# An eight-core audio tower: values written by narrow products, the quantiser on VectorE, weights in 2 KB rows, and new orders of all engines

**Trace summary.** One profiled execution on the slowest core, in us unless ns is written; L12 is line 12 of the kernel. 1 busy time (PEld: TensorE's weight loads), 2 busy tenths in 40 slices (PEclk: granted clock), 3 DMA queues, 4 the chain that ended last, 5 costly groups with the idle time before them and its releaser, 6 DMA issues.

```text
span 57.4 us, 1402 instructions; the slowest of 8 cores (54.5 to 57.4 us)
## 1 busy us (share of the span) xinstructions
PE 45.9 (80%) x512; PEld 33.8 (59%) x512; DVE 34.8 (61%) x138; ACT 33.1 (58%) x99; POOL 17.1 (30%) x29
## 2 busy tenths in 40 slices
PE   4985259999999999887999999699999975635610
PEld 1313056997897696757897976477677844303200
DVE  1007240940720348999999799999999252368630
ACT  5300061110379349769997996969157899996000
POOL 6807007007999990400000000000059022050000
PEclk9999955556999999999999999999999999999955
DMA  0697999999920012000210100120000000000422
GB/s 0 120 308 82 252 325 322 331 373 321 315 69 20 0 29 61 1 0 0 73 41 23 46 23 0 44 57 1 0 0 0 0 0 11 0 0 33 150 91 91
DMA packets 4450, 5.19 MB, mean 90 GB/s; under 512 B 571, under 2 KB 2908, under 8 KB 4444
## 3 DMA queue, kind: packets, MB, share of 16 engines
q1 hardware_dynamic: 4444, 5.10, 30.4%
HBM read 4.05 MB, written 0.52 MB: 80 GB/s over the span
## 4 chain that ended last, share of the span: by engine, by line
PE 44%; ACT 20%; DVE 17%; issue 7%; DMA 6%; SPq 1%; DVEq 0%
PE ps L630 8%; PE ps L610 6%; DMA X<-in_x 6%; PE ps L646 6%; PE ps L682 5%; PE ps L655 5%; DVE top L509 5%; ACT k L397 4%; PE ps L695 4%; PE ps L705 4%; ACT qf L442 3%; ACT xiT L447 2%; PE ps L720 2%; ACT q_shift L439 2%; DVE z L541 2%
## 5 line engine op out<-in xcount | busy, mean ns | idle before, releaser
L338 POOL TENSOR_TENSOR h2b<-h,bias_rows 128x256 f32<-128x256 f32 x4 | 3.7, 931 | 23.0 <-DVE h L549 23.0
L509 DVE MAX8 top<-s 128x8 f32<-128x63 f32 x64 | 8.7, 209 | 1.5 <-ACT s L409 1.3
L646 PE MATMUL ps<-hnT,wqk 128*128 128x128 f32 x64 | 8.7, 281 | 0.8 <-ACT v_rows L404 0.6
L646 PEld LDWEIGHTS ps<-hnT,wqk 128*128 128x128 f32 x64 | 7.8, 191 | 1.9 <-ACT v_rows L404 0.8
L630 PE MATMUL ps<-cst,xsT 128*128 128x256 f32 x16 | 6.3, 512 | 1.8 <-issue 1.7
L682 PE MATMUL ps<-cst,z 128*128 128x128 f32 x32 | 6.4, 287 | 0.6 <-DVE z L541 0.5
L276 POOL TENSOR_TENSOR X<-X 128x256 f32<-128x256 f32 x6 | 4.3, 722 | 8.0 <-DMA X<-in_x 8.0
L397 ACT ACTIVATE k<-ps,bk_par,cst 128x128 f32<-128x128 f32 x16 | 6.5, 470 | 0.0
L423 ACT ACTIVATE prT<-ps 128x512 f32<-128x512 f32 x8 | 4.7, 614 | 2.3 <-PE ps L684 2.1
L487 DVE SCALAR_TENSOR_TENSOR h<-ps,cst,pos_bias 128x256 f32<-128x256 f32 x4 | 1.9, 483 | 6.8 <-PE ps L630 6.8
L684 PE MATMUL ps<-minus_big,cut 128*128 128x128 bf16 x32 | 5.8, 219 | 0.0
(11 more groups left out here) (67 smaller groups left out, 77.1 us busy)
## 6 DMA issues: line engine op xcount, KB each, us to landing
X<-in_x SPq DMA_DIRECT2D x8, 256.0 KB, 7.0
wqk<-in_w_qk SPq DMA_DIRECT2D x2, 256.0 KB, 7.3
v<-v_rows SPq DMA_DIRECT2D x16, 32.0 KB, 1.9
out<-y SPq DMA_DIRECT2D x4, 128.0 KB, 1.7
cst<-in_w_front SPq DMA_DIRECT2D x1, 325.0 KB, 5.5
wv<-in_w_v SPq DMA_DIRECT2D x1, 256.0 KB, 8.1
wo<-in_w_out SPq DMA_DIRECT2D x1, 256.0 KB, 7.7
tern_i<-in_w_ffn SPq DMA_DIRECT2D x1, 256.0 KB, 7.6
```

Of the source, the lines that this page charges most:

```text
L509: last = nc.vector.max(out=top8[:, t, i, g, :], in_=s[:, t, i, g, 0:N])
L646: last = nc.tensor.matmul(chunks_in_psum("qk", t, c)[:, o, :], wqk[:, c, ci, o, :], hnT[:, t, ci, :], start=(ci == 0), stop=(ci == CH - 1))
```

**Old kernel.**

| what | before |
|---|---|
| time, median of 3 runs (lowest to highest) | 59.01 us (58.97 to 59.46) |
| the profiled execution: its own time | 59.21 us |
| its span on the slowest core (all cores) | 57.4 us (54.5 to 57.4) |
| mean granted TensorE clock, slowest core (all cores) | 0.918 (0.918 to 0.983) |
| TensorE busy | 45.9 us, 80% of the span, 512 instructions |
| VectorE busy | 34.8 us, 61%, 138 instructions |
| ScalarE busy | 33.1 us, 58%, 99 instructions |
| GpSimd busy | 17.1 us, 30%, 29 instructions |
| chain that ended last, by engine | TensorE 44%, ScalarE 20%, VectorE 17%, issue 7%, DMA 6% |

**Computes.**

```python
# x: 64 clips x 250 frames x 256 channels; all float32
h = concat(mean over 4 frames, fourier_features(position, 32)) @ W.T + b     # 63 tokens x 256
# attention on layernorm(h): 16 heads of 16 channels
q, k, v = split(layernorm(h) @ w_qkv + b_qkv)
scores = q @ k.T / 4                                # 63 x 63 for each head
keep the 6 largest scores of each row, the others become -1e9
h = h + (softmax(scores) @ v) @ w_out + b_out
# quantised feed-forward on layernorm(h)
x_int = clip(round(layernorm(h) / scale), -127, 127)
h = h + (x_int * scale) @ (ternary_weight - 1).T + bias
```

**Modification.** The values' product becomes eight products of 64 by 128 per tile, which leave the values of even and odd heads in the upper and lower 64 partitions, and ScalarE copies them straight to `v` in two copies; the buffer `v_rows` and the 16 transfers go. All three `qf` that ScalarE did (`qfa`, with `minus_rq` and `q_shift`) and its three `xiT` (`xia`) are done by VectorE. The token weight is a transfer of its own, ahead of `pos` and the constants; the weights of values, output and feed-forward are laid out by the host in rows of 2 KB per partition, as the token weight is; the value weight is loaded after all of x. The counts of fillers go from 6, 28, 4, 8 to 22, 18, 4, 6, and the lists of all four engines and the PSUM banks are new.

```diff
@@ -31,11 +31,11 @@
 WARM_UP = (8,)
-FILL = (6, 28, 4, 8)
-C_TOK, C_ID, C_INV, C_EVEN, C_ODD, C_COLS = 0, 4 * P, 5 * P, 5 * P + 1, 5 * P + 2, 5 * P + 3
+FILL = (22, 18, 4, 6)
+C_ID, C_INV, C_EVEN, C_ODD, C_COLS, C_ALL = 0, P, P + 1, P + 2, P + 3, 192
...
@@ -58,36 +58,36 @@
     "pool": """
-        frames:0 frames:1 frames:2 frames:21 frames:3 frames:31 tern:0 hb:0 hb:1 hb:2 hb:3 h2b:0 h2b:1 h2b:2
+        frames:0 frames:1 frames:2 frames:21 frames:3 frames:31 hb:0 h2b:0 hb:1 hb:2 h2b:1 tern:0 hb:3 h2b:2
         h2b:3
     "act": """
-        lsc:0 lv1:0 rs1:0 hnT:0 lv1:1 rs1:1 qk:0 qk:01 hnT:1 v:0 lv1:2 s:0 rs1:2 s:01 qk:1 qk:11 hnT:2 lv1:3
-        etop:0 rs1:3 v:1 s:1 s:11 qk:2 ln:0 hnT:3 qk:21 v:2 etop:1 qk:3 s:2 ln:1 s:21 qk:31 pT:0 pT:01 v:3
-        s:3 s:31 pT:1 etop:2 pT:11 oT:0 ln:2 etop:3 oT:1 ln:3 pT:2 pT:21 pT:3 oT:2 lv2:0 pT:31 rq:0 lv2:1
-        qfa:0 rq:1 oT:3 lv2:2 qfa:1 rq:2 xia:0 qfa:2 xia:1 lv2:3 rq:3 xia:2
+        lv1:0 rs1:0 hnT:0 qk:0 qk:01 lv1:1 rs1:1 s:0 hnT:1 s:01 lv1:2 rs1:2 lsc:0 qk:1 qk:11 etop:0 lv1:3
+        hnT:2 rs1:3 s:1 s:11 ln:0 qk:2 qk:21 hnT:3 v:0 etop:1 s:2 s:21 qk:3 qk:31 ln:1 v:1 pT:0 pT:01 etop:2
+        s:3 s:31 v:2 ln:2 oT:0 pT:1 pT:11 v:3 etop:3 oT:1 ln:3 pT:2 pT:21 oT:2 lv2:0 pT:3 rq:0 pT:31 lv2:1
+        rq:1 oT:3 lv2:2 rq:2 lv2:3 rq:3
     """,
     "dve": """
-        frames:01 pos:0 scl:0 h:0 st1:0 mv1:0 frames:11 hn:0 h:1 st1:1 mv1:1 hn:1 h:2 st1:2 mv1:2 max:0 hn:2
-        h:3 max:01 st1:3 ztop:0 mv1:3 cut:0 hn:3 den:0 max:1 max:11 shift:0 ztop:1 cut:1 z:0 den:1 z:01
-        max:2 shift:1 max:21 z:1 cut:2 z:11 ztop:2 max:3 max:31 den:2 ztop:3 cut:3 shift:2 den:3 z:2 shift:3
-        z:21 h2:0 z:3 h2:1 z:31 st2:0 st2:1 mv2:0 mv2:1 h2:2 st2:2 xi:0 mv2:2 xi:1 h2:3 st2:3 mv2:3 xi:2 y:0
-        qf:3 y:1 xi:3 y:2 xiT:3 y:3
+        frames:01 pos:0 h:0 st1:0 mv1:0 frames:11 hn:0 h:1 scl:0 st1:1 mv1:1 h:2 hn:1 st1:2 mv1:2 max:0 h:3
+        max:01 hn:2 st1:3 ztop:0 mv1:3 cut:0 hn:3 den:0 max:1 max:11 shift:0 ztop:1 z:0 cut:1 z:01 den:1
+        max:2 max:21 shift:1 ztop:2 z:1 cut:2 z:11 den:2 max:3 max:31 shift:2 ztop:3 z:2 z:21 den:3 h2:0
+        cut:3 shift:3 st2:0 z:3 z:31 mv2:0 h2:1 st2:1 mv2:1 qf:0 xi:0 h2:2 st2:2 mv2:2 qf:1 xiT:0 xi:1 qf:2
+        h2:3 xi:2 st2:3 xiT:1 mv2:3 xiT:2 y:0 qf:3 xi:3 y:1 xiT:3 y:2 y:3
     """,
     "pe": """
-        warm:0@7 pos:0@0 fill:0@7 tok:0@0<pos:0 tok:01@0 fill:1@7 tok:1@0<tok:0 tok:11@0 fill:2@7 hnT:0@1
-        fill:3@7 qk:0@1 qk:01@0<tok:1 hnT:1@2 tok:2@1<qk:0 v:0@3 tok:21@1 s:0@4 tok:3@1<tok:2 qk:1@3<v:0
-        tok:31@1 qk:11@4<s:0 v:1@1<tok:3 hnT:2@3<qk:1 s:1@4 qk:2@1<v:1 hnT:3@3 qk:21@4<s:1 v:2@1<qk:2 qk:3@3
-        s:2@4 qk:31@1<v:2 pT:0@3<qk:3 pT:01@4<s:2 v:3@1<qk:31 s:3@4<pT:01 pT:1@1<v:3 pT:11@3 pv:0@4<s:3
-        pv:1@3 proj:0@4 proj:1@3 pT:2@1 pT:21@5 pT:3@1<pT:2 pv:2@5 pT:31@1<pT:3 proj:2@5 pv:3@1 xiT:0@5
-        proj:3@1 xiT:1@3 ff:0@1<proj:3 ff:1@3 xiT:2@5 ff:2@5 xiT:3@3 ff:3@3
+        warm:0@5 fill:0@5 tok:0@7 pos:0@2 tok:01@7 fill:1@5 tok:1@7<tok:0 fill:2@5 hnT:0@6 fill:3@5 tok:11@7
+        qk:0@3 qk:01@0 tok:2@1 tok:21@1 s:0@3 tok:3@7<tok:1 hnT:1@0 tok:31@7 qk:1@1 qk:11@4<s:0 v:0@6
+        hnT:2@5 s:1@0 qk:2@4 qk:21@7 hnT:3@1<s:1 v:1@0 s:2@2 qk:3@1 qk:31@6<v:0 pT:0@5<s:2 v:2@7
+        pT:01@6<qk:31 s:3@1 v:3@5<pT:0 pv:0@6 pT:1@4<s:3 pT:11@0 proj:0@6 pv:1@7 pT:2@2 pT:21@0 proj:1@3
+        pv:2@0 pT:3@5 pT:31@2 proj:2@0 pv:3@3<proj:1 xiT:0@0<proj:2 proj:3@4 xiT:1@5 ff:0@6 xiT:2@0 ff:1@4
+        xiT:3@5 ff:2@3 ff:3@1
     """,
-def audio_tower(nc, x, w_pos, w_front, w_qk, w_v, w_out, b_rows, w_ffn, out):
+def audio_tower(nc, x, w_pos, w_tok, consts, w_qk, w_v, w_out, b_rows, w_ffn, out):
     T = x.shape[0]
-    D = w_v.shape[1]
+    D = w_v.shape[1] // 2
     N = 63
...
@@ -293,24 +292,18 @@
             load_chunk(0, 1)
+            sp.dma_start(wtok[:, :, :].rearrange("p c n -> p (c n)"), w_tok).then_inc(tok_w_in, 16)
             sp.dma_start(pos[:, :], w_pos).then_inc(pos_in, 16)
-            sp.dma_start(cst[:, :], w_front).then_inc(consts_in, 16)
+            sp.dma_start(cst[:, :], consts).then_inc(consts_in, 16)
             load(1)
                 sp.dma_start(wqk[:, c].rearrange("p i o n -> p (i o n)"), w_qk[c]).then_inc(qk_w_in[c], 16)
-            sp.dma_start(wv[:, :, :], w_v.rearrange("(c p) o -> p c o", p=P)).then_inc(v_w_in, 16)
             load(2)
             load(3)
-            sp.dma_start(wo[:, :, :], w_out.rearrange("(c p) o -> p c o", p=P)).then_inc(out_w_in, 16)
-            sp.dma_start(tern_i[:, :, :], w_ffn.rearrange("(c p) o -> p c o", p=P)).then_inc(ffn_w_in, 16)
+            sp.dma_start(wv[:, :, :].rearrange("p c o -> p (c o)"), w_v).then_inc(v_w_in, 16)
+            sp.dma_start(wo[:, :, :].rearrange("p c o -> p (c o)"), w_out).then_inc(out_w_in, 16)
+            sp.dma_start(tern_i[:, :, :].rearrange("p c o -> p (c o)"), w_ffn).then_inc(ffn_w_in, 16)
             sp.dma_start(bias_rows[:, :, :], b_rows.unsqueeze(0).broadcast_to([P, 2, D])).then_inc(b_rows_in, 16)
-            sp.wait_ge(v_cleared, 1)
-            for t in range(T):
-                sp.wait_ge(v_rows_done, t + 1)
-                for b in range(2):
-                    for par in range(2):
-                        sp.dma_start(v[64 * par:64 * par + 64, t, b, par, :, :].rearrange("p d j -> p (d j)"), v_rows[64 * b:64 * b + 64, t, par, :])\
-                            .then_inc(v_done[t], 16)
             for t in range(T):
...
@@ -400,9 +393,15 @@
             def copy_v(t, i):
+                if t == 0:
+                    act.wait_ge(v_cleared, 1)
                 act.wait_ge(v_ps, t + 1)
-                nc.scalar.activation(v_rows[:, t, :, :].rearrange("p a n -> p (a n)"), in_psum("v", t)[:, 0:D], ACT.Copy)\
-                    .then_inc(v_rows_done, 1)
+                for par in range(2):
+                    last = nc.scalar.activation(
+                        v[64 * par:64 * par + 64, t, :, :, par, :].rearrange("p b j d -> p (b j) d"),
+                        in_psum("v", t)[64 * par:64 * par + 64, 0:D].rearrange("p (j d) -> p j d", d=HD), ACT.Copy)
+                last.then_inc(v_done, 1)
...
@@ -651,9 +650,13 @@
                 until(hnT_done, t + 1)
-                for c in range(CH):
-                    last = nc.tensor.matmul(in_psum("v", t)[:, 0:D], hnT[:, t, c, :], wv[:, c, :],
-                                            start=(c == 0), stop=(c == CH - 1))
+                for b in range(2):
+                    for c in range(CH):
+                        for par in range(2):
+                            w = wv[:, c, :].rearrange("p (j a d) -> p a j d", a=2, d=HD)[:, par]
+                            last = nc.tensor.matmul(
+                                in_psum("v", t)[64 * par:64 * par + 64, b * P:(b + 1) * P],
+                                hnT[:, t, c, 64 * b:64 * b + 64], w, start=(c == 0), stop=(c == CH - 1))
                 last.then_inc(v_ps, 1)
...
@@ -687,14 +690,14 @@
-                until(v_done[t], 64)
+                until(v_done, t + 1)
                 until(pT_done, PARTS * (t + 1))
                                 in_psum("pv", t)[32 * r:32 * r + 32, c * P + 64 * b:c * P + 64 * b + 64],
-                                v[:, t, b, :, :, ROWS * c + r].rearrange("p a d -> p (a d)"),
+                                v[:, t, b, ROWS * c + r, :, :].rearrange("p a d -> p (a d)"),
                                 prT[:, t, r // RPP, r % RPP, c, 64 * b:64 * b + 64], start=True, stop=True)
...
@@ -730,7 +733,12 @@
-def constants(w_tok, w_cols, tokens, frames):
+def by_row(w):
+    return w.reshape(2, P, -1).transpose(1, 0, 2).reshape(P, -1)
+def constants(w_cols, tokens, frames):
...
@@ -778,17 +785,17 @@
     scale = np.broadcast_to(np.asarray(inputs["L0_ffn_act_scale"]).reshape(1, 1), (P, 1))
-    consts, features = constants(w_tok[:D], np.concatenate([by_channel, scale], axis=1), tokens, M)
+    consts, features = constants(np.concatenate([by_channel, scale], axis=1), tokens, M)
     w_pos = np.concatenate([w_tok[D:], np.asarray(inputs["L0_tok_b"]).reshape(1, -1)])
-    w_v = w_qkv[:, 2 * D:].reshape(D, HEADS // 2, 2, D // HEADS).transpose(0, 2, 3, 1).reshape(D, D)
     shared = {
         "w_pos": np.concatenate([features, w_pos], axis=1),
-        "w_front": consts,
+        "w_tok": by_row(w_tok[:D]),
+        "consts": consts,
         "w_qk": w_qkv[:, :2 * D].reshape(2, P, 2, 2, P).transpose(3, 1, 0, 2, 4).reshape(2, P, 4 * P),
-        "w_v": w_v,
-        "w_out": inputs["L0_attn_w_out"],
+        "w_v": by_row(w_qkv[:, 2 * D:]),
+        "w_out": by_row(np.asarray(inputs["L0_attn_w_out"])),
         "b_rows": np.stack([np.asarray(inputs["L0_attn_b_out"]), np.asarray(inputs["L0_ffn_bias"])]),
-        "w_ffn": np.asarray(inputs["L0_ffn_ternary_weight"]).T,
+        "w_ffn": by_row(np.asarray(inputs["L0_ffn_ternary_weight"]).T),
     }
     T = tiles.shape[0] // CORES
```

(18 more changed lines are left out.)

**Estimate beforehand.** The prediction took no single engine to bound the whole kernel, each stretch having its own limit. From 59.0 us it took 2.2 off at the start and 1.3 at the end, giving 55.5 us, range 53.4 to 57.7.

**Outcome.** New time over old: 0.930, so faster.

| what | before | after |
|---|---|---|
| time, median of the runs | 59.23 us | 54.98 us (54.87 to 55.55) |
| ratio to before, 95% interval | 1 | 0.930 (0.919 to 0.942) |
| the profiled execution: its own time | 59.21 us | 55.55 us |
| its span on the slowest core (all cores) | 57.4 us (54.5 to 57.4) | 53.8 us (52.0 to 53.8) |
| TensorE / VectorE / ScalarE / GpSimd busy | 45.9 / 34.8 / 33.1 / 17.1 us | 44.3 / 38.6 / 30.2 / 17.6 us |

A forecast was written before the change was run, and what follows sets the result against it.

The forecast's parts named there:

- Step 1: Head: the first tile's 2.2 us wait behind 28 fillers and the second tile's token products goes; 2.2 us taken off.
- Step 2: Middle: VectorE is full, 4.00 of 4.00 us, but can begin earlier, so the early gain of 2.2 us is kept.
- Step 3: End: ScalarE's 1.25 us per tile for the quantiser against VectorE's 0.41; of 2.5 us in all, 1.3 counted as gain.
- Step 4: Values: four small transfers per tile go, nothing seen waiting for them, ScalarE gets one more short copy per tile; counted zero.
- The way to the other side: Early stretch and middle: late loads in in-order queues hold ready work, giving 60.0 us; slower by over 1% had chance 0.06.

**Why the time came out as predicted, and which steps did not.**

The prediction was 55.5 us for a kernel of 59; measured were 54.98 us, ratio 0.930 (0.919 to 0.942). The total is right; two of its steps are not, and that they cancel is luck.

**The main cause is TensorE's clock in the head, and the shorter head that goes with it.** Before, TensorE stood idle for its loads between the warm-up and the position product, and again ahead of the first token product. The slowest core of the kernel before (the idle time before a line and what ended it stand at its end):

```profile
4.89 0.70 PE L624 MATMUL ps<-pos 33*128 33x256 f32 x2 [0.86 <-DMA pos<-in_w_pos]
...
5.52 0.52 PE L610 MATMUL ps<-const-bfloat16-1.0 128*128 128x128 bf16 x6
...
7.77 2.04 PE L630 MATMUL ps<-cst,xsT 128*128 128x256 f32 x4 [1.73 <-issue]
```

After the 1.73 us its granted clock was 0.50 of full from 8 to 12 us (the 1.2 GHz level), and 28 fillers took 3.19 us where a core at full speed took 1.81. On four other cores the six fillers had taken 0.82 us instead of 0.52: there TensorE had not yet come up to full speed. The change sends 22 fillers right behind the warm-up and queues the token weight first, so that work meets work. All eight cores then run two token products in 0.65 to 0.70 us, none in 1.22, with at most 1.07 us idle ahead of them. On three of the cores the 22 fillers took 2.41 to 2.48 us and on two 1.46, so they do two things: they bring the clock up where it is not up yet, and hold it where it is.

With only the 22 put back to 6, the changed kernel took 56.47 us, ratio 0.960, which gives back 1.5 to 1.8 of the 4.1 us. With all four runs of fillers put back, and the second tile's token product again whole ahead of the first transpose, it took 57.41 us, 2.0 more than the change by the ratios. With only the loads put back it took 57.49 us, 2.4 more, since the token weight then landed 2.05 us after the last filler on the slowest core, and the clock fell there. These losses overlap and must not be added. The Trainium skill, page "TensorE: Matmul & The Clock Gate", section "What's actually happening", says that the throttled state is the default one and that activity releases it. These traces agree: on some cores the first fillers ran at half speed (0.82 us for six), and on cores that had come up work ran at half speed again after idle stretches of 1.73, 2.05 and 2.57 us, where the granted clock was 0.50 and 28 fillers took 3.19 us for 1.81, or 18 took 2.13 for 1.22.

**Step 1, the early gain of 2.2 us, put down to waiting behind 28 fillers and the other tile's product.** The wait itself went as said, from 2.16 to 0.15 us. But the step was too small and had the wrong lead: it named the clock of 0.50 and gave it no term of its own. The first queries-and-keys product starts 3.68 us earlier, as the rows it needs are also ready 1.8 us earlier. The count and the order are not enough: with 18 fillers and the new order kept, and 6 ahead of them, the time is 56.47 us. What kept the sum near is the failure of step 2: 3.68 less 1.75 is 1.93, close to the 2.2.

**Step 2, "I take the early gain to be kept".** This step failed. 1.75 us are given back on the slowest core. Of these, 0.70 go because the third tile's token products, now ahead of the first scores in TensorE's fixed order, wait for x: their second sum is ready at 16.22 us, and where it was ready at 14.51 the first `max` began 1.6 us earlier. (In the same stretch VectorE's `hn` took 0.85 us instead of 0.41 beside a sum on GpSimd.) The other 1.05 go in VectorE's full stretch, where its busy time grew from 21.62 to 22.79 us. There GpSimd's additions of the bias run beside VectorE, one since VectorE's list lets it start ahead of the last tile's `cut` and `shift`, two since GpSimd's list has them later: one `shift` takes 0.71 us for 0.17 and a pair of `z` 2.05 for 1.27, 1.32 us more, on every core. This is read from the trace; neither old order was tried. The Trainium skill, page "SBUF — State Buffer", section "SBUF: two separate sides", tells of one port pair that VectorE and GpSimd share: the one whose instruction starts first has it for the whole instruction, and the other waits. This trace agrees: `cut`, which began 0.17 us ahead of a GpSimd addition, kept its 1.20 us, the addition took 1.62 for 0.72, and the `shift` behind it ended 0.04 us after the addition. So the length of VectorE's work depends on what runs beside it.

**Step 3, the end, 1.3 us.** The stage from the last `z` to the last `y` went from 11.32 to 9.60 us, 1.7, on the slowest cores. The quantiser is part of it: with it put back on ScalarE the kernel took 55.95 us, ratio 0.940 (0.932 to 0.949), 0.6 us more than the change by the ratios with overlapping intervals, and the stage took 10.50 instead of 9.40 us on core 0 of each, with VectorE waiting 1.51 us for one of ScalarE's `qf`. So the mechanism is right, and its worth is put at 0.6 to 1.1 us; the rest of the 1.7 comes with the new lists and was not isolated.

**Step 4, nothing for the values.** This held: with wide products, the copy to rows and the 16 transfers put back the kernel took 55.06 us, ratio 0.920 (0.909 to 0.931), no slower. The new way of the values gives nothing, and costs ScalarE 1.3 us of busy time where it has time to spare.

**The way to the other side,** late loads in fixed orders that cost more than the end gives back, was real in kind and small in size: 0.70 us. Its 60.0 us does not follow from the terms it names: they are 2.2 us lost early and an unsized loss in the middle, against 1.3 gained at the end.

What stays open: the stretch from the first queries-and-keys product to the first `max` takes 4.7 us on core 1 of the changed kernel, where x is in time, and 6.5 before, as the values' products and the second tile's transpose no longer stand ahead of the first scores. That is 1.8 us by the traces, and was not undone alone; on the slowest core the load of x hides it. Of the 4.1 us, what remains beyond the clock's 1.5 to 1.8 and the quantiser's 0.6 to 1.1 was not taken apart between the loads and the lists.

**What to carry to other kernels.**

In this kernel fillers paid where they left little idle time on either side: right behind the warm-up, ahead of the first product that waits for a load, and long enough to reach it to about 1 us. The same 22 fillers in the kernel before, behind a product that waits, gave 0.5 us instead of 1.5 to 1.8, so move the load and the fillers together.

When an early gain meets a list in fixed order, look for the next load in it before calling the gain kept; and before moving an off-path engine's work, look at what it will run beside.

A kernel on eight cores is timed by its worst one. Compare a step's durations over all cores: before, two cores already ran the head at full speed (spans 54.5 and 54.7 us), and the slowest (57.4 us) took 3.19 us for fillers that took 1.81 there. Not all of the difference is the clock, as the loads also landed at other times; with only the first fillers put back to 6 the changed kernel lost 1.5 to 1.8 us.

**What was not expected of the hardware.**

The granted clock of a window can read 1.00 while products run at half speed. With all four runs of fillers put back in the changed kernel, core 0 reads 1.00 from 8 to 12 us, and 28 fillers take 3.08 us there, 1.80 on core 5. On core 0 the six fillers of the start had already taken 0.84 us instead of 0.52; on a core where they took 0.51 (core 3) the same window reads 0.50. So in these traces the record shows a fall, but not that the clock had not yet come up. The duration of a known product is the surer sign. The Trainium skill, page "TensorE: Matmul & The Clock Gate", section "Seeing it yourself", warns that records of the clock gate have been unreliable; this case agrees.

In the same program and run, cores differ in whether TensorE is at full speed when the first load lands. With 6 fillers in the changed kernel the first two token products took 0.70 us on three cores and 1.10 to 1.22 on five. Of these five, three had not yet come up (their six fillers took 0.84 to 0.85 us), and two had come up and fell again in 2.57 and 2.87 us of idle time (0.52 for the six).

A GpSimd addition of 128x256 took 0.72 us alone and 1.62 beside VectorE's work, and a VectorE step of only 16 columns grew from 0.17 to 0.71 us, on all eight cores alike.
